# A causal mask added by VectorE while it takes maxima, in place of half of the mask matmuls

### What does this kernel compute?

```python
Q = jnp.einsum('bsd,hkd->bhsk', x, WQ)
K = jnp.einsum('bsd,hkd->bhsk', x, WK)
V = jnp.einsum('bsd,hkd->bhsk', x, WV)
scores = jnp.einsum('bhqd,bhkd->bhqk', Q, K) / math.sqrt(d_k)
scores = jnp.where(causal, scores, -jnp.inf)
probs = jax.nn.softmax(scores, axis=-1)
attn = jnp.einsum('bhqk,bhkv->bhqv', probs, V)
return jnp.einsum('bhsv,hdv->bsd', attn, WO)
```

### What does the change do?

Scores of query blocks 3 and 4 get no mask matmul; VectorE adds a mask of 512 columns (its last 128 are the triangle) and takes the maximum in one instruction, writing the masked scores back into the bank. V keeps one column of ones in place of 16, so the product with V fills 17 rows of each 32 in opsum; the others are cleared once at the start. The maxima are transposed at place 13, on TensorE behind all other work of that place.

```diff
-TURN = 12
+TURN = 13
-    V = sb("V_sb", [P, 2, TB, H, 2 * DH])
+    V = sb("V_sb", [P, 2, TB, H, DH + 1])
-    tri = sb("tri", [P, P], BF16)
+    causal = sb("causal", [P, S], BF16)
+    tri = causal[:, S - P:S]
@@ max_unit (TensorE)
-                pe.matmul(out, QS[0:ROWS1, h, qt * P:(qt + 1) * P], KS[0:ROWS1, h, 0:cols], start=True, stop=False)
-                mm = pe.matmul(out[:, cols - P:cols], identb[:], tri[:], start=False, stop=True)
+                by_add = qt >= 2
+                mm = pe.matmul(out, QS[0:ROWS1, h, qt * P:(qt + 1) * P], KS[0:ROWS1, h, 0:cols], start=True, stop=by_add)
+                if not by_add:
+                    mm = pe.matmul(out[:, cols - P:cols], identb[:], tri, start=False, stop=True)
@@ pv (TensorE)
-                mm = pe.matmul(opsum[32 * j:32 * j + 32, kb * P:S], V[:, b.odd, kb, GH * g + j, :],
+                mm = pe.matmul(opsum[32 * j:32 * j + DH + 1, kb * P:S], V[:, b.odd, kb, GH * g + j, :],
@@ the places of TensorE
-                    if ahead and u == TURN:
-                        max_turn(*ahead)
...
                         for kb in PV_AT[u]:
                             pv(*before, kb)
+                    if ahead and u == TURN:
+                        max_turn(*ahead)
@@ VectorE
+        dve.memset(opsum[:], 0.0).then_inc(ones_ready, 1)
@@ reduce_max (VectorE)
+            if qt >= 2 and b.first and g == 0:
+                dve.wait_ge(const_ready, 3)
             dve.wait_ge(max_full, b.times(NG * U1, n + 1))
+            if qt >= 2:
+                dve.tensor_tensor_reduce(out=score[:, n % 3, 0:cols], in0=score[:, n % 3, 0:cols], in1=causal[:, S - cols:S],
+                                         scale=1.0, scalar=2 * MASKED, op0=ALU.add, op1=ALU.max,
+                                         accum_out=mx[:, g % 2, heads[0], qt:qt + 1]).then_inc(max_free, 1)
+                return
```

More of the change, by code:

```diff
@@ L326, in _ @@
         pool.memset(identb[:], 0.0).then_inc(const_a, 1)
-        pool.memset(tri[:], 0.0).then_inc(const_a, 1)
+        pool.memset(causal[:], 0.0).then_inc(const_a, 1)
         pool.memset(V[:, :, :, :, DH:], 1.0).then_inc(ones_ready, 1)
@@ L332, in _ @@
                                pattern=[[-1, P]], channel_multiplier=1).then_inc(const_ready, 1)
-        pool.affine_select(out=tri[:], in_=tri[:], compare_op=ALU.is_ge, fill=MASKED, base=0,
+        pool.affine_select(out=tri, in_=tri, compare_op=ALU.is_ge, fill=MASKED, base=0,
                            pattern=[[-1, P]], channel_multiplier=1).then_inc(const_ready, 1)
@@ L590, in _ @@
                 max_turn(Batch(0), 0)
-        pe.wait_ge(ones_ready, 3)
+        pe.wait_ge(ones_ready, 4)
         for b in batches(pe):
```

### Where does the old version spend its time?

One profiled execution on the slowest core, in us unless ns is written; L12 is line 12 of the kernel. 1 busy time (PEld: TensorE's weight loads), 2 busy tenths in 40 slices (PEclk: granted clock), 3 DMA queues, 4 the chain that ended last, 5 costly groups with the idle time before them and its releaser, 6 DMA issues. The chain is left out here.

```text
span 1555.0 us, 30904 instructions
## 1 busy us (share of the span) xinstructions
PE 1369.5 (88%) x9809; PEld 942.2 (61%) x9810; DVE 976.8 (63%) x2268; ACT 756.8 (49%) x1577; POOL 613.4 (39%) x758
## 2 busy tenths in 40 slices
PE   4689999999999999999999769997729999999987
PEld 3356556655665666566655445554418878878776
DVE  6697777777777777777777367676644434433433
ACT  2365655565556556655665453111104555555544
POOL 2123322332233223322332220677764555555545
PEclk9699999999999999999999989999969999999999
DMA  8111211121111111111111030465534666665655
GB/s 271 62 63 58 66 62 63 60 66 59 63 61 63 63 62 61 64 64 63 60 66 59 2 102 14 160 202 191 166 124 79 98 98 99 99 103 92 96 86 73
DMA packets 134866, 134.64 MB, mean 87 GB/s; under 512 B 24128, under 2 KB 128320, under 8 KB 134720
## 3 DMA queue, kind: packets, MB, share of 16 engines
q1 hardware_dynamic: 108608, 96.96, 20.0%
q0 software_dynamic: 26112, 35.81, 13.7%
HBM read 34.49 MB, written 47.33 MB: 53 GB/s over the span
## 5 line engine op out<-in xcount | busy, mean ns | idle before, releaser
L664 DVE TENSOR_REDUCE mx<-score 128x1 f32<-128x384 f32 (+3 forms) x704 | 430.9, 636 | 177.9 <-PE score L541 169.3
L417 ACT ACTIVATE PR<-logit 128x512 f32<-128x512 f32 x640 | 367.7, 605 | 343.7 <-PE logit L563 341.5
L350 POOL TENSOR_SCALAR_AFFINE_SELECT PR<-PR 128x640 f32<-128x640 f32 (+2 forms) x384 | 173.0, 482 | 455.3 <-ACT PR L417 455.3
L540 PE MATMUL score<-KS,QS 96*128 96x128 bf16 (+3 forms) x1024 | 274.3, 308 | 12.7 <-DMA KS<-part 7.3
L1577 POOL DMA_INDIRECT out<-e_y,e_rows x136 | 211.7, 1557 | 180.1 <-issue 103.3
L563 PE MATMUL logit<-QS,KS 98*128 98x256 bf16 (+3 forms) x1024 | 238.1, 301 | 19.5 <-DMA QS<-nm 13.1
L541 PE MATMUL score<-tri,identb 128*128 128x128 bf16 x1024 | 199.1, 223 | 0.0
L1477 PE MATMUL e_pu<-ew_hi,e_xT 128*128 x544 | 194.8, 399 | 0.0
L1562 DVE TENSOR_TENSOR e_h<-e_gate,e_pu 128x256 f32<-128x256 f32 x136 | 57.3, 421 | 205.3 <-ACT e_gate L1547 199.4
L576 PE MATMUL opsum<-PR,V_sb 128*32 128x512 f32 (+3 forms) x2048 | 153.2, 440 | 2.0 <-issue 2.0
L1058 POOL DMA_INDIRECT sorted_rows<-rows,idx x128 | 129.4, 1011 | 44.0 <-issue 31.5
(11 more groups left out here) (157 smaller groups left out, 2146.4 us busy)
## 6 DMA issues: line engine op xcount, KB each, us to landing
QS<-part SPq DMA_DIRECT2D x384, 64.0 KB, 2.6
KS<-part SPq DMA_DIRECT2D x384, 64.0 KB, 2.6
e_rows<-sorted_rows SPq DMA_DIRECT2D x136, 129.0 KB, 2.6
out<-sums SPq DMA_DIRECT2D x16, 512.0 KB, 3.2
x_sb<-x SPq DMA_DIRECT2D x3, 2048.0 KB, 18.5
x_sb<-ew SPq DMA_DIRECT2D x12, 512.0 KB, 5.1
out<-e_y,e_rows POOLq DMA_INDIRECT x136, 3.9
x_sb<-x SPq DMA_DIRECT2D x4, 512.0 KB, 5.5
```

Source lines behind the costliest of these rows:

```text
L350: pool.affine_select(out=v, in_=v, compare_op=ALU.is_ge, fill=0.0, base=0, pattern=([[0, v.shape[1]]] if k < 2 else []) + [[1, P]], channe ...
L417: act.activation(PR[:, g % 2, k // 5, k % 5, :], logit[:, n % 2, :], ACT.Exp).then_inc(logit_free, 1)
L540: pe.matmul(out, QS[0:ROWS1, h, qt * P:(qt + 1) * P], KS[0:ROWS1, h, 0:cols], start=True, stop=False)
L664: dve.tensor_reduce(mx[:, g % 2, heads[0]:heads[0] + len(heads), qt], score[:, n % 3, 0:cols * len(heads)].rearrange("p (j k) -> p j k", k ...
```

### What were the times without the change?

| what | us |
|---|---|
| median of three runs | 1556.2 |
| the profiled execution, its own time | 1556.8 |
| its span in the profile | 1555.0 |
| TensorE matmuls busy over the span | 1369.5 |
| VectorE busy over the span | 976.8 |
| stretch 200 to 600 us: TensorE busy | 378.4 of 400 |
| the same stretch: VectorE busy | 298.2 of 400 |
| the same stretch: ScalarE busy | 235.5 of 400 |

### Faster or slower?

Change in run time: -1.2%.

| kernel | median us (lowest to highest) | against the kernel before, 95% interval |
|---|---|---|
| before | 1557.5 (1555.1 to 1559.1), 4 runs | |
| the whole change | 1534.5 (1531.7 to 1544.4), 4 runs | 0.9879 [0.9854, 0.9905] |

The change makes the kernel faster by 1.2%, which is 18.8 us of 1557.5 us (14.8 to 22.7); the medians differ by 23 us. The profiled execution spans 1530.0 us, 25 us less than before. 1513 us were forecast, 43 us less than before.

The account below looks back on a forecast made before the run. TensorE was taken to bound the attention. From 1556 us, 31 for mask matmuls and 15 for the later transpose of the maxima come off and 3 for new waits are added: 1513 us, range 1496 to 1539 us.

Parts of the forecast that it names:

- That TensorE bounds the attention: In the attention, TensorE is busy in nine tenths or more of nearly every slice, while VectorE mostly waits for scores.
- The masks, priced at 0.06 us each and 31 us in all: On TensorE, 512 of the 1024 mask matmuls go, each holding it for 0.06 us: 31 us less.
- The turn at place 13: Transposing the maxima later removes waits for the last maximum, 30 us over 64 steps; half, 15 us, is won.
- The DMA of the maxima: It starts later, so the next step's logits wait for it oftener; hence only half of 30 us is won.
- The 3 us set aside for new waits: Between the engines, which have less slack, new waits take back about 3 us.
- The combined instruction: On VectorE, masking and maximum in one cost about the plain maximum's 689 ns, perhaps 0.06 us more, covered by idle time.
- The rival: VectorE's masking maximum takes twice the plain one, 14.6 us a step against 12.9; kernel near 1660 us; 0.08 for slower.
- The narrow V: In the product with V, 17 columns stream the same columns as before, so no gain was given.

### Why was the prediction right in direction and wrong in size?

The change made the kernel faster, from 1557.5 to 1534.5 us (ratio 0.9879 [0.9854, 0.9905]); 1513 us had been forecast, 43 us below the 1556.2 us known then: 31 us for the masks, 15 us for transposing the maxima one place later, less 3 us of new waits between the engines. **The main cause of the gain is the mask matmuls that TensorE no longer does.** With the mask moved to VectorE and the maxima still turned at place 12 the kernel took 1534.4 us (ratio 0.9855 [0.9819, 0.9892]), as much as the whole change gives; with the turn (the transpose of the maxima) moved to place 13 alone it took 1554.2 us (ratio 0.9997 [0.9974, 1.0021]), no gain that can be measured. So of about 20 us that did not come, the turn's 15 us are the larger part, and the masks, which brought 21 us by the medians, the other.

**That TensorE bounds the attention: right.** In the profiled executions it is idle for 5% of the stretch from 200 to 800 us before (31.3 us of 600) and for 6% after (36.9 us), and less work on it shortened the steps.

**The masks, priced at 0.06 us each and 31 us in all: right in mechanism, too large in what reached the end.** A sequence (the four steps of one of the 16 sequences, where TensorE does not wait for the DMA of the maxima) went from 51.67 to 50.05 us with the mask alone, while TensorE's waits in it grew from 2.11 to 2.29 us: 1.80 us less of other time for 32 matmuls, 0.056 us each. Directly, the next matmul starts 59 ns after a mask matmul, in the median of the kernel before. The distance from start to start was the right measure, and the 223 ns that the profile shows for one the wrong one: 512 of those would have made 114 us. But 512 x 0.056 is 28.8 us, and from the first to the last transpose of the maxima the kernel with the mask alone is 21.5 us shorter: 0.18 us a sequence went into longer waits, about 3 us in all (the wait for the last maximum grew by 0.42 us, another of 0.24 us went), and the rest into steps that differ from the others, at the start and the end and where a DMA of the maxima comes late. In single executions the latter differ from kernel to kernel, and how much of it belongs to the change stays open.

**The turn at place 13, from which 15 us were expected: this is the step that failed.** It was taken that half of the wait removed from TensorE is won, and that the DMA of the maxima is what takes the other half back. With the turn moved alone, the 1.87 us of waits at the transpose did vanish in each sequence. But 0.86 us came ahead of logit matmuls, which need a bank that ScalarE's exponentials have emptied. And the wait ahead of AT1, the second group of transposes of the attention output, at place 12, rose from 0.24 to 0.75 us; it ends with the remainder, VectorE's last reading of the bank that these transposes need. A sequence got 0.23 us shorter, and the kernel no faster. The timeline shows how for AT1. It gives start and duration in us, then the instruction, and in brackets the idle time before it; first the kernel before, end of the second step of a sequence:

```profile
444.19 1.05 PE L493 MATMUL misc<-xnT,wqk_sb 128*128 128x512 f32 x3
...
446.28 0.59 ACT L396 ACTIVATE part<-misc 128x512 bf16<-128x512 f32 x1
...
446.91 0.69 DVE L692 SCALAR_TENSOR_TENSOR rem<-misc,part 128x512 f32<-128x512 f32 x1
...
446.91 0.28 PE L548 MATMUL score<-ident,mx 128*16 128x128 f32 x1 [0.23 <-DVE mx L664]
...
447.65 0.66 PE L503 MATMUL misc<-ident,attn 128*128 128x128 f32 x4 [0.24 <-DVE rem L692]
```

and the same place in the kernel after:

```profile
432.72 1.06 PE L494 MATMUL misc<-xnT,wqk_sb 128*128 128x512 f32 x3
...
434.76 0.59 ACT L397 ACTIVATE part<-misc 128x512 bf16<-128x512 f32 x1
...
435.38 0.69 DVE L703 SCALAR_TENSOR_TENSOR rem<-misc,part 128x512 f32<-128x512 f32 x1
...
436.13 0.66 PE L504 MATMUL misc<-ident,attn 128*128 128x128 f32 x4 [0.81 <-DVE rem L703]
```

The transposes of AT1 need the bank that the projection of K fills. From that projection to them the chain (last matmuls, ScalarE's copy, VectorE's remainder, AT1) takes 3.46 us before (444.19 to 447.65) and 3.41 us after (432.72 to 436.13). The kernel before spent part of it waiting for the last maximum and transposing the maxima. Without that wait, and with less work, TensorE came to the end of the same chain earlier and waited there. The wait for the last maximum ran at the same time as others; taking it out uncovered them. As the same two waits came with the turn moved alone, they are the turn's and not the masks'.

ScalarE's exponentials empty the two banks of logits, and are the other such chain. With the mask on VectorE and exponentials over half of the columns (390 ns instead of 609; the other half left out), the later turn was worth 0.57 us a sequence and 8.6 us (1506.1 against 1514.7 us) instead of 0.29 us and nothing that can be measured. That is a part, not all; the wait for the remainder ahead of AT1 stayed at 0.73 us.

Part of what took the turn's gain back shows as no idle time: with the turn moved alone a sequence lost 0.50 us of idle time and became only 0.23 us shorter. Added up from start to start without the idle time shown, its 64 logit matmuls took 9.18 us against 8.76 in the kernel before, 0.42 us more, and the 8 transposes of the attention output 0.93 against 1.09 us; all others agree to 0.02 us for each kind of matmul. A mask matmul is shown as busy for 223 ns though the next one can start 59 ns later, so a wait shorter than that difference shows no idle time. TensorE's weight loads ahead of the logits show it: between 200 and 800 us they wait for ScalarE's exponentials for 20.7 us in the kernel before and for 44.1 us with the turn moved alone.

```profile
PEld logit L563 <- ACT PR L417: 20.7, 69, 0.3
```

```profile
PEld logit L563 <- ACT PR L417: 44.1, 117, 0.7
```

**The DMA of the maxima, which was to take back half of the turn: the direction fits, but it was not alone.** The next view has TensorE's waits for it over all 64 steps (40 to 900 us): the kernel before, the turn moved alone, the mask alone, the whole change.

```profile
PE logit L563 <- DMA QS<-nm: 13.1, 7, 9.8
```

```profile
PE logit L563 <- DMA QS<-nm: 17.1, 11, 10.0
```

```profile
PE logit L566 <- DMA QS<-nm: 15.7, 11, 9.4
```

```profile
PE logit L566 <- DMA QS<-nm: 20.4, 15, 9.6
```

With the turn at place 13 they are 4.0 and 4.7 us longer, and 3.8 us longer in the pair with short exponentials (13.2 and 17.0 us). A gain of 0.29 us a sequence is 4.6 us over 16 sequences, so this DMA may be what ate the little that the turn had left. Each of these numbers comes from one execution, and no run here took the DMA's wait away, so that is not shown. The 3 us set aside for new waits were near the 0.18 us a sequence, about 3 us, that the mask alone added, but far below what came with the turn.

**The combined instruction, taken as costing about what the maximum does: right.** It takes 703 ns against 689 for the plain maximum over 512 columns and 573 against 549 over 384, and 142 ns for a second instruction that fetches the accumulator, mostly overlapped. With plain maxima in its place, and no mask for them at all, a sequence took 49.77 us against 49.76 with the whole change. The rival, in which it takes twice the time of the maximum and the kernel 1660 us, did not come. The second instruction fits what the Trainium skill says in "VectorE: DVE Perf Modes", section "Two Vector instructions with no wait between them": that an operation which also writes out its accumulator is two instructions.

**The narrow V (17 columns in place of 32), given nothing:** not run alone, and part of the kernel called the mask alone. The product with V takes 2.36 us for its 32 matmuls of a step before and 2.35 us after, so at most about 1 us of the gain over 64 steps is its own.

### What carries over to other kernels?

Price a matmul that goes away by the distance to the next one's start in a full stretch, not by its duration, and do not expect all of it at the end (here 28.8 us of matmuls made 21.5 us). Before a wait on the bounding engine is counted as a gain, look at the two or three instructions of that engine behind it, and ask of each when its own inputs will be there; a wait that runs beside others of nearly its length is worth only the difference. Here work moved to an engine that mostly waits for the bounding one cost nothing (49.77 us a sequence without it, 49.76 with it); ask whether its own chain to the next hand-over stays within the slack it has there.

### What was not expected?

ScalarE looks idle for 40% of the attention, and in the kernel with the mask alone (the turn at place 12) no matmul row between 200 and 800 us shows an idle time that ends with an exponential. Still, shortening each exponential by 0.22 us shortened a sequence, with its 40 exponentials, by 1.41 us (50.05 to 48.64) and the kernel by 20 us. The hand-over through the two banks of logits cost the bounding engine time that shows as no idle time of a matmul, only in the distances between their starts and in its weight loads (31.0 us of waits for ScalarE between 200 and 800 us, 15.3 us with the short exponentials).

Moving ScalarE's copy of opsum by three places, with no work added, cost 38 us (1572.4 against 1534.5 us): the transposes that need it stand at place 1 of the next step, and waited for it 2.95 us a sequence.
